# A four-layer gated decoder on one core: another order of the opening loads and steps, and late weights in seven portions

### What is the reference?

```python
h = layernorm(x)
for l in range(4):
    q, k, v = split(rmsnorm(h, n1[l]) @ Wqkv[l].T + bqkv[l])
    h = h + causal_attention(rope(q), rope(k), v) @ Wo[l].T + bo[l]
    qc = rmsnorm(h, n2[l]) @ Wq_c[l].T
    kc, vc = split(memory @ Wkv_c[l].T)
    h = h + attention(qc, kc, vc, mask_from(seg_ids)) @ Wo_c[l].T
    h3 = rmsnorm(h, n3[l])
    h = h + (silu(h3 @ Wg[l].T) * (h3 @ Wu[l].T)) @ Wd[l].T
x = x + tanh(g_xattn[0]) * rmsnorm(h, nf)
x = x + tanh(g_ffn[0]) * fp8_gemm(layernorm(x), kernel)             # KW
x = x + tanh(g_xattn[1]) * two_way_attention(layernorm(x), memory)  # WX
x = x + tanh(g_ffn[1]) * top1_of_4_experts(layernorm(x))            # WV, WP
```

### Which lines change?

The input of the second batch gets a semaphore of its own; W1 is issued ahead of the tables, and the POOL permutation of W1 is put ahead of that of W2. The layernorm's variance and root come ahead of the spare rows on PE and ACT, and `choose_rows` behind both centrings on DVE. Extra matmuls whose results nobody reads (`busy`, and more places for `warm`) run on PE in the opening and in layer 0. The first W3 is issued at the piece `late`, where the four late loads were; these are cut into seven portions, each issued behind one row of maxima in layers 1 to 3. Each layer's next W1 is issued behind the row of maxima that follows its old place.

```diff
     if b == 0:
-        c += [(("permute1", 0), [("pool", 0.85)], []), (("permute2", 0), [("pool", 0.45)], []),
+        c += [(("permute1", 0), [("pool", 0.85)], []), (("permute2", 0), [("pool", 0.45)], [("permute1", 0)]),
               (("kvc", 0), [("pe", 0.8), ("act", 0.5)], [("permute2", 0), ("vals", 0)]),
...
         since = max([end] + [releases(*last[k]) for k in covered if last[k]])
-        if at - since > WARM_GAP and (l is None or l or piece[0] not in ("norm", "rope", "vals", "smax", "kvc")):
+        if at - since > WARM_GAP and (l is None or l or piece[0] not in ("vals", "smax", "kvc")):
             found[piece, l] = int((at - since) * WARM_SHARE / WARM_UNIT)
...
         return self.turn[i] if i >= 0 else None
+def next_rows():
+    turn = order("sp")
+    return {next(u for u in turn[turn.index((("w1", 1), l)):] if u[0][0] == "mrow") for l in range(LAYERS)}
+W1_BEHIND = next_rows()
...
-        s_first, s_segs, s_eps = sem("x_loaded"), sem("segments_loaded"), sem("eps_set")
+        s_first, s_other, s_segs, s_eps = sem("x_loaded"), sem("x_other_loaded"), sem("segments_loaded"), sem("eps_set")
         s_tables, s_halves = sem("tables_loaded"), sem("halves_loaded")
...
-        late = [(WX, "wx"), (WP, "wp"), (WV, "wv"), (KW, "kw")]
+        def quarter(tile, name, i):
+            return tile[:, i * 1024:(i + 1) * 1024], d[name][:, i * 1024:(i + 1) * 1024]
+        late = [[(KW[:, :], d["kw"]), (WX[:, :], d["wx"])]]
+        late += [[quarter(WP, "wp", i)] for i in range(2)] + [[quarter(WV, "wv", i)] for i in range(4)]
+        spots = [(l, b, n) for l in range(1, LAYERS) for b, n in ((0, 1), (0, 2), (1, 2))]
+        late = dict(zip(spots, late))
         N_ZEROS = 2 * B + 3
-        N_FIRST, N_TABLES, N_HALVES = 16 * (B + 1), 16 * (1 + len(PERMUTED)), 16 * (len(TRIANGLES) + 2)
+        N_FIRST, N_OTHER, N_TABLES, N_HALVES = 32, 16 * (B - 1), 16 * (1 + len(PERMUTED)), 16 * (len(TRIANGLES) + 2)
         N_SEGS, N_CONST = 16 * 10, 16 * len(TILES)
-        N_LATE = 16 * len(late)
+        N_LATE = 16 * sum(map(len, late.values()))
         N_MASK = 6
...
             sp.dma_start(ONESD[:, :], d["onesd"]).then_inc(s_first, 16)
+            sp.dma_start(IDB[:, :], d["idb"]).then_inc(s_ident, 16)
             for b in range(1, B):
-                sp.dma_start(XO[b][:, :], d["x"][b]).then_inc(s_first, 16)
-            sp.dma_start(IDB[:, :], d["idb"]).then_inc(s_ident, 16)
+                sp.dma_start(XO[b][:, :], d["x"][b]).then_inc(s_other, 16)
+            sp.dma_start(W1[:, :], d["w1"][0]).then_inc(s_w1, 16)
             sp.dma_start(SEGC[:, :], d["segc"]).then_inc(s_segc, 16)
             sp.dma_start(VEC[:, :], d["vec"]).then_inc(s_tables, 16)
-            sp.dma_start(W1[:, :], d["w1"][0]).then_inc(s_w1, 16)
             sp.dma_start(BV[:, :], d["bv"][0]).then_inc(s_w1, 16)
...
                 sp.dma_start(KIDX[x:x + STEP, 1, :], d["kidx"][HALF:HALF + STEP]).then_inc(s_segs, 16)
-            sp.dma_start(W3[:, :], d["w3"][0]).then_inc(s_w3, 16)
...
                       .then_inc(m_landed[p][b], 16)
+                    if (piece, l) in W1_BEHIND and l < LAYERS - 1:
+                        for k in range(B):
+                            sp.wait_ge(W.free(("vals", k), l), W.read(("vals", k), l))
+                        sp.dma_start(W1[:, :], d["w1"][l + 1]).then_inc(s_w1, 16)
+                        sp.dma_start(BV[:, :], d["bv"][l + 1]).then_inc(s_w1, 16)
+                    if p == PORTIONS - 1:
+                        for tile, src in late.get((l, b, n), ()):
+                            sp.dma_start(tile, src).then_inc(s_late, 16)
                 elif s in ("values", "cvalues") and at[0] == NG - 1:
                     sp.wait_ge(W.free(piece, l), W.read(piece, l))
                     regroup(sp, b, OD, 1, den_landed[b])
-                elif s == "w1" and l < LAYERS - 1:
-                    for k in range(B):
-                        sp.wait_ge(W.free(("vals", k), l), W.read(("vals", k), l))
-                    sp.dma_start(W1[:, :], d["w1"][l + 1]).then_inc(s_w1, 16)
-                    sp.dma_start(BV[:, :], d["bv"][l + 1]).then_inc(s_w1, 16)
                 elif s == "w2" and l < LAYERS - 1:
...
                 elif s == "late" and l == 0:
-                    sp.wait_ge(s_mask, N_MASK)
-                    for tile, name in late:
-                        sp.dma_start(tile[:, :], d[name]).then_inc(s_late, 16)
+                    sp.dma_start(W3[:, :], d["w3"][0]).then_inc(s_w3, 16)
...
         def _(pe):
-            pe.wait_ge(s_first, N_FIRST)
             def room(u, l=None):
...
+            def busy(u, n, lhsT, rhs):
+                for _ in range(n):
+                    pe.matmul(W.at(u, 0)[:, 0:512], lhsT, rhs, start=True, stop=True)
+            def columns(n):
+                return IDB[:, :].rearrange("p (n k) -> p n k", n=1).broadcast_to([P, n, P])
+            pe.wait_ge(s_zeros, 1)
+            busy(("rows", 0, 0), 6, QST[0][:, 0, 0:P], QST[0][:, 0, :])
+            pe.wait_ge(s_first, N_FIRST)
             for b in range(B):
+                if b:
+                    pe.wait_ge(s_other, N_OTHER)
                 general(("mean", b, 0), 0, ONESD[:, :], XO[b][:, :])
+            pe.wait_ge(s_ident, 16)
+            busy(("rows", 0, 0), 4, IDB[:, :], columns(NT))
+            for b in range(B):
+                pe.wait_ge(ln_sq[b], 1)
+                general(("var", b, 0), 0, ONESD[:, :], SQR[b][:, :])
             pe.wait_ge(s_choice, N_CHOICE)
...
                 mm.then_inc(W.full(u, 0), 1)
-            for b in range(B):
-                pe.wait_ge(ln_sq[b], 1)
-                general(("var", b, 0), 0, ONESD[:, :], SQR[b][:, :])
+            busy(("mean", 0, 0), 5, IDB[:, :], columns(NT))
...
+            for b in range(B):
+                root(("var", b, 0), b, 0, 1, ln_rs[b])
             for i in range(2):
...
                 act.sem_inc(W.free(u, 0), 1)
-            for b in range(B):
-                root(("var", b, 0), b, 0, 1, ln_rs[b])
...
-            choose_rows()
             dve.wait_ge(s_first, N_FIRST)
             for b in range(B):
+                if b:
+                    dve.wait_ge(s_other, N_OTHER)
                 centre(b, 0, XO[b])
-            last_key_columns()
+            choose_rows()
             for b in range(B):
                 normed(b, 0, X[b], x_ready[b])
                 dve.wait_ge(x_ready[b], 1)
                 squares(b)
+            last_key_columns()
             dve.wait_ge(s_tables, N_TABLES)
```

### What does the profiler show before the change?

The page is one execution under the profiler, slowest core; times in us unless marked ns, Lnnn a source line. Parts: engine busy times, 40 slices in busy tenths (PEclk is TensorE's granted clock), DMA queues, the critical chain, the costliest instruction groups (busy, mean ns, idle before and its releaser), DMA issues.

```text
span 843.7 us, 14193 instructions
## 1 busy us (share of the span) xinstructions
PE 703.4 (83%) x5797; PEld 325.8 (39%) x5799; DVE 507.3 (60%) x851; ACT 421.3 (50%) x576; POOL 61.4 (7%) x107
## 2 busy tenths in 40 slices
PE   4568578897878898978778998877799889899997
PEld 1334333333344433334444343334343325354443
DVE  5799823476898425769864165987633754732502
ACT  4117387563445773635557745365775545333200
POOL 3300100001110000110100001110000000000000
PEclk8759889999998999999999999999999999999999
DMA  5501711212131122211311213040122000000000
GB/s 125 160 21 46 240 40 46 78 32 79 54 96 35 40 60 57 63 54 48 96 36 41 77 40 108 12 118 10 42 60 64 21 25 18 0 1 0 13 0 13
DMA packets 32265, 45.77 MB, mean 54 GB/s; under 512 B 6832, under 2 KB 24240, under 8 KB 31946
## 3 DMA queue, kind: packets, MB, share of 16 engines
q1 hardware_dynamic: 27850, 33.43, 14.4%
q0 software_dynamic: 4352, 11.44, 4.6%
HBM read 12.37 MB, written 0.52 MB: 15 GB/s over the span
## 4 chain that ended last, share of the span: by engine, by line
PE 51%; DVE 25%; ACT 14%; issue 6%; DMA 3%; SPq 1%; ACTq 0%; another core or an unknown queue 0%; DVEq 0%
DVE mx L1683 14%; PE wide L1180 10%; ACT prob L1362 8%; PE wide L1290 7%; PE wide L929 4%; PE wide L1021 4%; PE wide L1298 3%; PE wide L1022 3%; PE wide L1120 3%; PE wide L957 2%; PE wide L1029 2%; PE wide L1199 2%; PE wide L972 1%; DMA od<-oa 1%; ACT ra L1326 1%
## 5 line engine op out<-in xcount | busy, mean ns | idle before, releaser
L1683 DVE TENSOR_REDUCE mx<-wide 128x2 f32<-128x768 f32 (+4 forms) x240 | 233.8, 1034 | 50.5 <-PE wide L1089 27.6
L1362 ACT ACTIVATE prob<-wide 128x1024 f32<-128x1024 f32 (+1 forms) x224 | 212.8, 1025 | 42.1 <-PE wide L1133 41.8
L1057 PE MATMUL wide<-kstack,qstack 64*128 64x512 bf16 (+3 forms) x512 | 69.1, 332 | 41.9 <-DVE mx L1683 19.8
L1120 PE MATMUL wide<-qstack,kstack 64*128 64x384 bf16 (+3 forms) x512 | 67.7, 340 | 28.2 <-DVE mx L1683 12.7
L1180 PE MATMUL wide<-prob,va 128*32 128x512 f32 (+3 forms) x1024 | 75.6, 435 | 6.7 <-ACT prob L1362 6.2
L957 PE MATMUL wide<-ident_bf 128*128 128x512 bf16 x301 | 75.2, 385 | 4.4 <-issue 4.4
L1366 ACT ACTIVATE oa<-wide 128x512 f32<-128x512 f32 x64 | 38.0, 598 | 59.7 <-PE wide L1180 59.7
L1334 ACT ACTIVATE mt<-wide 32x512 bf16<-32x512 f32 x32 | 18.6, 580 | 75.8 <-PE wide L1101 75.8
L1290 PE MATMUL wide<-qstack,wv_t 128*128 128x512 f32 x128 | 55.9, 593 | 0.6 <-DVE qstack L1821 0.6
L1690 DVE TENSOR_TENSOR on<-on,od 128x512 f32<-128x512 f32 x16 | 11.1, 691 | 75.0 <-ACT od L1374 70.5
L1180 PEld LDWEIGHTS wide<-prob,va 128*32 128x32 f32 x1024 | 31.7, 109 | 51.1 <-issue 35.8
(11 more groups left out here) (213 smaller groups left out, 995.9 us busy)
## 6 DMA issues: line engine op xcount, KB each, us to landing
qstack<-part SPq DMA_DIRECT2D x96, 128.0 KB, 2.5
kstack<-part POOLq DMA_DIRECT2D x48, 128.0 KB, 3.3
od<-oa SPq DMA_DIRECT2D x16, 256.0 KB, 2.5
on<-oa POOLq DMA_DIRECT2D x16, 256.0 KB, 2.7
w<-in_w SPq DMA_DIRECT2D x4, 832.0 KB, 4.8
wv_t<-in_wv SPq DMA_DIRECT2D x1, 2048.0 KB, 11.6
w<-in_w SPq DMA_DIRECT2D x4, 320.0 KB, 2.9
qstack<-cross_rows SPq DMA_DIRECT2D x10, 128.0 KB, 3.2
```

Source lines behind the costliest of these rows:

```text
L1057: pe.matmul(slot[:, o:o + keys], QST[b][r, i0 + k, t * P:(t + 1) * P], KST[b][r, i0 + k, 0:keys], start=(k == 0), stop=False, skip_group_c ...
L1120: pe.matmul(slot[:, o:o + L - kt * P], KST[b][r, i, kt * P:(kt + 1) * P], QST[b][r, i, kt * P:L], start=(c == 0), stop=False, skip_group_c ...
L1362: nc.scalar.activation(PR[0:rows, E.buffer(piece, l), :], W.at(piece, l)[0:rows, :], ACT.Exp, scale=SCALE).then_inc(W.free(piece, l), 1)
L1683: v.tensor_reduce(MX[b][:, p, t, :, i:i + n], banks.rearrange("p a (h k) -> p a h k", k=k), AX.X, ALU.max).then_inc(W.free(piece, l), 1)
```

### What were the times without the change?

| what | value |
|---|---|
| median of 3 runs | 850.02 us (846.04 to 853.38) |
| the profiled execution | 845.82 us, span 843.7 us |
| PE busy | 703.4 us, 83% of the span |
| DVE busy | 507.3 us, 60% |
| ACT busy | 421.3 us, 50% |
| POOL busy | 61.4 us, 7% |
| first 25 us: PE, DVE, ACT busy | 12.05, 13.21, 10.74 us; granted PE clock 0.82 |
| 25 to 50 us | 15.72, 22.93, 0.00 us; 0.70 |
| 50 to 75 us | 19.86, 23.98, 13.06 us; 0.66 |
| 75 to 100 us | 18.64, 22.98, 11.83 us; 0.96 |
| 100 to 150 us | 38.06, 15.84, 35.44 us; 0.89 |

### Faster or slower?

New time over old: 0.9896, so faster.

Ten runs of the changed kernel have a median of 842.16 us (838.98 to 845.46), ten of the kernel before 851.58 us (846.04 to 854.81). The ratio is 0.9896, 95% interval 0.9876 to 0.9916: 1.0% faster, or 9.4 us between the medians. The ratio is estimated from all runs with its interval and is not quite the quotient of the two medians, here and in the experiments.

A forecast was written before the change was run, and what follows sets the result against it. The prediction took the chain setting the end to be bound at the opening's restack and the stall behind the late load. From 850 us, 5 + 6 + 1.5 = 12.5 us gained gave 838 us, range 829 to 847.

The forecast's parts named there:

- 5 us in the opening: Start of layer 0: roots first and W1 early let the queries' restack move from 33.42 to near 28; 5 us gained.
- a stall behind the late load: Layer 0, around 89.47 us: 3.6 MB hold back two small transfers; moving them removes the stall, about 6 us by PE's list.
- later W1 loads: Later layers: the moved W1 loads were to gain perhaps 1 to 2 us, counted as 1.5 in the sum.
- the ropes would end 6 to 9 us earlier: Opening: with the root starting near 13 and W1 early, the ropes were estimated to end 6 to 9 us earlier.
- SP's list: Opening: SP's hand-written load list, still ending near 28 us, was to limit the restack's move, leaving 5 us.
- the wait of the first score matmul for the restacked queries: Layer 0 opening: a 6.62 us wait lets the first score matmul start only at 40.15; an earlier start was to carry on.
- the way to the other side: Layers 1 to 3: portions and W1 loads delay transfers seven times some 2 us, batch order absorbs the opening; about 852 us.

### Why was the prediction right, and which terms were off?

The forecast was 838 us from 850, a gain of 12.5 us made of 5 us in the opening, 6 us from a stall behind the late load in layer 0, and 1.5 us from later W1 loads. Measured were 842.16 us from 851.58, a gain of 9.4 us, inside the stated range of 829 to 847. Two of the three terms were too large and the third, at 6 to 8 us measured, was not, so that the sum came out this near is in part luck.

**The main cause is the late load.** Before, 3.6 MB of weights for the part behind the layers were issued on SP's queue at 88.60 to 90.42 us. Behind them in the same queue, with two 128 KB copies, W1 and its bias in between, stood two small transfers on which the softmax of the two batches waited: a 32 KB row of maxima and 256 KB of denominators. The denominators took 12.4 us from issue to use instead of 2.5, and ACT stood still. With only the late loads put back into the changed kernel it took 850.33 us, ratio 0.9987 to the kernel before where the whole change has 0.9896: about 8 us. With the late weights moved, and the first W3 and the next W1 with them, but the opening's order as before, the kernel took 846.13 us against 853.49, ratio 0.9931: about 6 us. In the two profiles the copies of the negated maxima lead by 3.1 us ahead of this place, by 10.0 behind it and by 9.2 from the next copy on. The prediction said 6 us, sized by the 5.69 us that PE's scores stood idle and not by ACT's 12 us: right. ACT's exponentials of the second batch came 10.1 us earlier (97.47 instead of 107.57), 3.1 of them from the opening, and its scores wait for DVE's maxima now, for no transfer.

The Trainium skill, "DMA: Bandwidth & Descriptors", section "Queues, rings and completion order", says that on each DMA engine descriptors of one issuer's ring are consumed in ring order. The trace agrees, by and large: in the kernel before, what SP issued at 89.47 (the largest load), 91.87 (W1) and 93.97 us (the denominators) landed in that order, at 101.1, 103.9 and 106.4 us, though W1's bias, issued 0.5 us ahead of the row of maxima, landed 1 us behind it. W1's place did not matter: with W1 ahead of the row of maxima ACT waited 12.43 us for the denominators, and with the late loads put back and W1 behind that row 13.14. Order is not all of it: a regroup of the same size that POOL issued on its own queue at 94.56 us landed at 103.1, ahead of the denominators, but took 8.5 us instead of 2.7 with the DMA engines near fully busy. How the cost divides between the order in the queue and the shared engines is open.

**The opening was sized at 5 us and gave 3.8 at DVE's first maxima, of which 3.1 were left at 90 us.** The step that was too large is that the ropes would end 6 to 9 us earlier, with SP's list, ending near 28 us, as the only limit behind them. The list did end at 28.96. But the first norm stood behind a wait for all tables, of which the sine table landed 13.1 us after its issue. So the norm came only 1.3 us earlier, and the ropes 3.76 us, most of that from the permuted W1, for which PE had waited 2.2 us; the restack was issued at 29.67. The prediction also took the wait of the first score matmul for the restacked queries as what held the chain. In both profiles it was DVE, busy without a gap with the ropes of both batches until 41.65 and now 37.89 us, while the first score matmul started at 40.15 and now 36.55. The two moved together, so the size was little hurt. Behind them stands one more limit: with the norm waiting for its vectors alone it came 3.5 us earlier, and the first score matmul at 37.00, no earlier, with the DMA share at 0.95 from 24 to 37 us. I had treated an earlier issue as an earlier landing.

**A dependence that the prediction did not see:** it took the two halves as independent terms. The new opening alone, with W3 still at the end of the opening's loads, took 853.77 us against 852.44, ratio 1.0015 (0.9995 to 1.0035): no gain, its first score matmul at 39.49 instead of 36.55 us. W3's 832 KB, harmless before because the restack was issued 5.9 us behind them, were now issued 0.4 us ahead of it, and its transfers took a median of 6.3 us to land instead of 3.6. Moving W3 out is what let the opening through: with W3 moved and the late loads back in layer 0 the first score matmul starts at 36.57. How much of its 3 us reaches the end is less well known than the rest: the changed kernel has 0.9896 (0.9876 to 0.9916), the one with the loads moved but the opening's order as before 0.9931 (0.9895 to 0.9967), and these intervals overlap a little.

**The W1 term (1.5 us) is not there.** From the middle of layer 0 to the end of layer 2 the changed kernel's lead over the kernel before, read at the copies of the maxima, stays between 8.2 and 9.2 us. Nor do the seven portions cost anything that shows there, so the way to the other side, in which they hold back later transfers, did not come true. No run puts W1 alone back.

**The extra matmuls show no gain.** Without them the kernel took 841.81 us, ratio 0.9890 (0.9854 to 0.9927), the same, and the first score matmul came 0.4 us later. Nor was the higher clock of the opening theirs: the granted clock is 1.00 from 12 to 20 us with them and from 12 to 19 without, where the kernel before has 0.50 from 16 to 26. The norm waits for the sine table either way. The prediction gave them no term.

### What carries over to other kernels?

Look at what stands behind a bulk load in the same queue: a load that nobody needed for over 500 us cost 6 to 8 us because a row of 32 KB and 256 KB of denominators stood behind it, and cutting it into portions issued right behind a small urgent transfer took the cost away here. Another queue is no full way out: a transfer on POOL's queue was slowed as well, from 2.7 to 8.5 us. Before crediting an earlier issue, read the DMA share of the stretch into which it moves: an earlier restack ran into a weight load once and into the other batch's restack another time, and landed about when it had landed before. Before crediting a shorter wait, see whether the engine behind it was free: here DVE was busy past the end of that wait. And before reading the gain off one pair of profiles, set other profiles beside it: here the one profile of the kernel before kept its clock at two places where all six others lost it. When two parts of a change touch the same queue, do not add their gains; try each alone.

### What did the runs show of the hardware?

The cosine and sine tables, 256 KB each, are loaded with their rows split two ways, and from 6 to 12 us, while they were in flight, the DMA share was 0.1 to 0.3; the sine table landed 13.1 us after its issue, where an `x` of 256 KB took 2.8. The Trainium skill, "DMA: Bandwidth & Descriptors", section "Why a DMA increments its semaphore by 16 and not by 1", says that a transfer runs on the largest number of engines, up to 16, that divides both sides' slowest dimension; for a form of 2 by 64 rows that would be two, an estimate by that page, which the low share fits. Another form of the load was not tried.

One kernel's executions can differ by more than this change is worth: the kernel before ranged from 845.88 to 857.83 us in 25 runs, and the changed kernel's ten went from 838.98 us at a mean granted clock of 0.950 to 845.46 at 0.939. The granted clock goes between 1.00 and 0.50 (2.4 and 1.2 GHz). In the changed kernel it fell between 518 and 520 us, after PE had done nothing from 513.7 to 517.5 us.
